# A transformer layer on one core: the first three sequences add the two halves of their context in PSUM instead of with VectorE

## The edit

For sequences 0, 1 and 2 each head takes four products of 33 and 32 columns instead of two of 65: the second and fourth of them add the low part of v onto the same 32 PSUM columns as the high part. The VectorE sum of the two parts is left out for these sequences, and the multiplication by the reciprocal reads PSUM; the reciprocal goes to a tile in SBUF. The column of ones moves from the end of `v_parts` to its front, for all sequences. With it the order of the steps of the first sequences is changed on all four engines, and `keep_warm` pairs between them go from 41 to 29. The loop over pairs and the part behind it keep their order. In the diff the order lists of ScalarE, TensorE and VectorE are cut behind their beginnings.

```diff
@@ -42,6 +42,7 @@
 J = INTER // P
 NPAIR = J // 2
 HH = NQ // 2
+DIRECT = 3
 VW = 2 * HD + 1
 SCALE = float(HD) ** -0.5
 P_SCALE = 2.0**12
@@ -117,7 +118,7 @@
 ident16 = sb("ident16", [P, P], F16)
 q_st, k_st = sb("q_st", [P, NQ // 2, S], F16), sb("k_st", [P, 2, S], F16)
 v_parts = [sb("v0_parts", [P, VW], F16), sb("v1_parts", [P, VW], F16)]
-raw_max = sb("raw_max", [P, NQ])
+raw_max, rden_sb = sb("raw_max", [P, NQ]), sb("rden_sb", [P, NQ])
 w_norm, w_bound, bound = sb("w_norm", [P, C]), sb("w_bound", [P, C, B]), sb("bound", [P, 1])
@@ -213,6 +214,10 @@
     return roped[:, 0:NQ].rearrange("p (i r) d -> p i r d", i=2)
+def summed_on_pe(t):
+    return isinstance(t, int) and t < DIRECT
 def qkv_bank(t):
     return mlp_bank[0] if second(t) else bank_a[:]
@@ -239,6 +244,8 @@
 def rden_of(t, i):
+    if summed_on_pe(t):
+        return rden_sb[:, HH * i:HH * i + HH]
     return head_bank(t, i)[:, 512 - HH:512]
@@ -308,9 +315,9 @@
         wait(pool, qkv_done, t + 1)
         if not second(t):
             wait(pool, ctx_mm, 2 if isinstance(t, int) and t == 2 else 2 * t)
-        nc.gpsimd.tensor_tensor(parts[:, 0:HD], v, zeros[:], ALU.add).then_inc(v_step, 1)
+        nc.gpsimd.tensor_tensor(parts[:, 1:1 + HD], v, zeros[:], ALU.add).then_inc(v_step, 1)
         wait(pool, v_step, t + 1)
-        nc.gpsimd.tensor_tensor(parts[:, HD:2 * HD], v, parts[:, 0:HD], ALU.subtract).then_inc(v_done, 1)
+        nc.gpsimd.tensor_tensor(parts[:, 1 + HD:VW], v, parts[:, 1:1 + HD], ALU.subtract).then_inc(v_done, 1)
     def scales():
         pool.wait_ge(unscale_done, 1)
@@ -371,19 +378,19 @@
     rstd1_of(0, 0)
     rstd1_of(1, 1)
     qk_low(0)
-    v_unscales()
     split_v(0)
     qk_low(1)
+    v_unscales()
     rstd1_of(2, 0)
-    split_v(1)
+    rstd1_of(3, 1)
     mlp_scales(0)
-    mlp_scales(1)
-    rstd1_of(3, 1)
-    split_v(2)
-    rope_sum(2)
     mlp_invs(0)
     o_unscales()
+    split_v(1)
+    rope_sum(2)
+    mlp_scales(1)
     mlp_invs(1)
+    split_v(2)
     qk_low(2)
     rstd2_of(0, 0)
     rstd2_of(1, 1)
...
@@ -577,83 +584,83 @@
         nc.scalar.activation(wo_hi[:], wo_sb[:], ACT.Copy, scale=mlp_scale[:, 2:3]).then_inc(o_w_hi, 1)
+    load_sin()
     qkv_weight_high()
     square1(0, 0, None)
     qkv_weight_norms()
-    load_sin()
     norm1_high(0, 0, None)
     norm1_high(1, 1, None)
     square1(1, 1, None)
     rope_tables()
     qkv_out(0, 0)
-    load_exp()
+    norm1_high(2, 0, 1)
+    square1(2, 0, 1)
     qk_high(0)
     qkv_out(1, 1)
+    square1(3, 1, 1)
     k_out(0)
     q_out(0)
-    norm1_high(2, 0, 1)
+    load_exp()
     qk_high(1)
-    square1(2, 0, 1)
     exps(0, 0)
-    exps(0, 1)
-    square1(3, 1, 1)
-    p_high(0, 0)
     k_out(1)
     q_out(1)
+    p_high(0, 0)
+    exps(0, 1)
...
@@ -848,10 +855,15 @@
         wait(pe, v_done, t + 1)
         wait(pe, p_lo_done, 2 * t + i + 1)
+        v = v_parts[second(t)]
         for h in range(HH):
+            sums = head_bank(t, i)[:, h * VW:(h + 1) * VW]
             for k, part_of_p in enumerate((pT_hi, pT_lo)):
-                mm = nc.tensor.matmul(head_bank(t, i)[:, h * VW:(h + 1) * VW], part_of_p[:, HH * i + h],
-                                      v_parts[second(t)][:], start=(k == 0), stop=(k == 1))
+                if summed_on_pe(t):
+                    nc.tensor.matmul(sums[:, 0:1 + HD], part_of_p[:, HH * i + h], v[:, 0:1 + HD], start=(k == 0), stop=False)
+                    mm = nc.tensor.matmul(sums[:, 1:1 + HD], part_of_p[:, HH * i + h], v[:, 1 + HD:VW], start=False, stop=(k == 1))
+                else:
+                    mm = nc.tensor.matmul(sums, part_of_p[:, HH * i + h], v[:], start=(k == 0), stop=(k == 1))
         mm.then_inc(ctx_mm, 1)
     def turn_context(t, mid):
@@ -955,76 +967,72 @@
     bound_sum()
     first_warm(SPARE["before_qkv"])
     project_qkv(0, 0)
+    ada_scale(1)
     project_qkv(1, 1)
-    ada_scale(1)
     keep_warm(5)
     turn_qk(0)
     keep_warm(4)
     scores(0)
     gram(0)
-    keep_warm(2)
+    turn_qk(1)
     turn_probs(0, 0)
-    turn_qk(1)
     spread_tops(0)
+    scores(1)
     project_qkv(2, 0)
     gram(1)
-    scores(1)
+    turn_probs(0, 1)
+    context(0, 0)
+    keep_warm(9)
+    context(0, 1)
+    turn_probs(1, 0)
     spread_tops(1)
-    turn_probs(0, 1)
-    keep_warm(9)
-    turn_probs(1, 0)
-    context(0, 0)
-    context(0, 1)
-    keep_warm(2)
     turn_probs(1, 1)
-    keep_warm(4)
+    turn_context(0, True)
+    keep_warm(3)
     context(1, 0)
-    turn_context(0, True)
-    keep_warm(2)
     context(1, 1)
     project_out(0, True)
     turn_context(1, True)
     project_out(1, True)
     turn_qk(2)
-    keep_warm(4)
+    project_qkv(3, 1)
     scores(2)
     turn_x2(0, 0, None)
-    project_qkv(3, 1)
+    turn_x2(1, 1, None)
+    keep_warm(2)
+    turn_probs(2, 0)
     keep_warm(6)
-    turn_probs(2, 0)
-    turn_x2(1, 1, None)
-    keep_warm(3)
     turn_probs(2, 1)
     mlp_piece(0, 0, True)
...
@@ -1209,16 +1217,21 @@
         heads_ps = head_bank(t, i)[:, 0:HH * VW].rearrange("p (h w) -> p h w", w=VW)
         wait(dve, ctx_mm, 2 * t + i + 1)
         wait(dve, ctx_done, 2 * (t - 1) + i + 1)
-        nc.vector.reciprocal(rden_of(t, i).unsqueeze(2), heads_ps[:, :, 2 * HD:VW]).then_inc(rden_done, 1)
-        nc.vector.tensor_reduce(ctx_sum[:, half], heads_ps[:, :, 0:2 * HD].rearrange("p h (k d) -> p h d k", k=2), AX.X,
-                                ALU.add).then_inc(ctx_summed, 1)
+        nc.vector.reciprocal(rden_of(t, i).unsqueeze(2), heads_ps[:, :, 0:1]).then_inc(rden_done, 1)
+        if not summed_on_pe(t):
+            nc.vector.tensor_reduce(ctx_sum[:, half], heads_ps[:, :, 1:VW].rearrange("p h (k d) -> p h d k", k=2), AX.X,
+                                    ALU.add).then_inc(ctx_summed, 1)
     def normalise(t, i):
         half = slice(HH * i, HH * i + HH)
         wait(dve, rden_done, 2 * t + i + 1)
-        wait(dve, ctx_summed, 2 * t + i + 1)
+        sums = ctx_sum[:, half]
+        if summed_on_pe(t):
+            sums = head_bank(t, i)[:, 0:HH * VW].rearrange("p (h w) -> p h w", w=VW)[:, :, 1:1 + HD]
+        else:
+            wait(dve, ctx_summed, 2 * (t - DIRECT) + i + 1)
         wait(dve, c_turned, t)
-        nc.vector.tensor_tensor(ctx_n[:, half], ctx_sum[:, half], rden_of(t, i).unsqueeze(2).broadcast_to([P, HH, HD]),
+        nc.vector.tensor_tensor(ctx_n[:, half], sums, rden_of(t, i).unsqueeze(2).broadcast_to([P, HH, HD]),
                                 ALU.mult).then_inc(ctx_done, 1)
     def c_low(t):
@@ -1410,103 +1423,103 @@
     bound_terms()
     qkv_weight_low()
     norm1_low(0, 0)
+    ident_half()
     unscales()
     norm1_low(1, 1)
     rope(0, 0)
     rope_sum(0)
-    ada_of(1)
-    ident_half()
     q_low(0)
     rope(1, 1)
+    ada_of(1)
     rope_sum(1)
     ada_top()
+    norm1_low(2, 0)
     row_max(0, 0)
+    q_low(1)
     row_max(0, 1)
-    q_low(1)
     gram_top(0)
-    norm1_low(2, 0)
     inv_squares(0)
     p_low(0, 0)
+    row_max(1, 0)
+    rope(2, 0)
+    o_weight_low()
+    gram_top(1)
+    row_max(1, 1)
+    p_low(0, 1)
     weight_high(0)
+    ada_scaled()
+    context_sums(0, 0)
     weight_high(1)
-    gram_top(1)
-    row_max(1, 0)
-    row_max(1, 1)
-    inv_squares(1)
-    o_weight_low()
-    p_low(0, 1)
-    rope(2, 0)
-    context_sums(0, 0)
     context_sums(0, 1)
-    p_low(1, 0)
+    weight_high(2)
     normalise(0, 0)
     normalise(0, 1)
+    inv_squares(1)
+    p_low(1, 0)
     p_low(1, 1)
     context_sums(1, 0)
     c_low(0)
     context_sums(1, 1)
     normalise(1, 0)
     normalise(1, 1)
-    weight_low(0)
+    mlp_unscales()
+    norm1_low(3, 1)
     residual(0)
     c_low(1)
-    norm1_low(3, 1)
+    norm1_low(4, 0)
+    weight_high(3)
     residual(1)
-    ada_scaled()
-    weight_high(2)
-    weight_high(3)
+    weight_low(0)
     norm2(0, 0)
     weight_low(1)
     row_max(2, 0)
     weight_low(2)
+    norm2(1, 1)
     row_max(2, 1)
-    norm2(1, 1)
+    weight_low(3)
     rope(3, 1)
-    weight_low(3)
     norm2_low(0)
     norm2_low(1)
...
```

More of the change, by code:

```diff
@@ L393, in _ @@
             split_v(3)
+            rstd2_of(2, 0)
             rope_sum(4)
-            rstd2_of(2, 0)
             qk_low(4)
             low_of_pair(0, 0)
+            low_of_pair(0, 1)
+            rstd1_of(5, 1)
+            low_of_pair(0, 2)
             split_v(4)
-            low_of_pair(0, 1)
-            low_of_pair(0, 2)
-            rstd1_of(5, 1)
             rstd2_of(3, 1)
@@ L588, in _ @@
             qkv_out(0, 0)
-            load_exp()
+            norm1_high(2, 0, 1)
+            square1(2, 0, 1)
             qk_high(0)
             qkv_out(1, 1)
+            square1(3, 1, 1)
             k_out(0)
             q_out(0)
-            norm1_high(2, 0, 1)
+            load_exp()
             qk_high(1)
-            square1(2, 0, 1)
             exps(0, 0)
-            exps(0, 1)
-            square1(3, 1, 1)
-            p_high(0, 0)
             k_out(1)
             q_out(1)
+            p_high(0, 0)
```

(85 more changed lines are left out.)

## The program it belongs to

```python
h = ada_rms(x, time_emb, ln1_w, ln1_tw)
q = (h @ Wq.T).reshape(b, s, NQ, HD).transpose(0, 2, 1, 3)     # NQ = 8, HD = 32
k = (h @ Wk.T).reshape(b, s, NKV, HD).transpose(0, 2, 1, 3)    # NKV = 1
v = (h @ Wv.T).reshape(b, s, NKV, HD).transpose(0, 2, 1, 3)
q, k = apply_rope(q, pos_ids), apply_rope(k, pos_ids)
scores = jnp.einsum('bkgsd,bktd->bkgst', qg, k) / jnp.sqrt(jnp.float32(HD))
attn = jax.nn.softmax(scores, axis=-1)
ctx = jnp.einsum('bkgst,bktd->bkgsd', attn, v)
x = res + ctx @ Wo.T
h = ada_rms(x, time_emb, ln2_w, ln2_tw)
mlp = jax.nn.silu(h @ Wg.T) * (h @ Wu.T) @ Wd.T
return x + mlp
```

## The kernel as it stood

| | before |
|---|---|
| time, median of 3 runs | 239.39 us (239.37 to 239.49) |
| the profiled execution's own time | 239.5 us |
| its span in the profile | 237.6 us |
| TensorE (PE) busy | 226.8 us (95%) |
| VectorE (DVE) busy | 187.3 us (79%) |
| ScalarE (ACT) busy | 174.6 us (73%) |
| GpSimd (POOL) busy | 101.6 us (43%) |
| granted TensorE clock | 1.00 |

### One profiled run, no edit

How to read it: one execution, slowest core, us unless ns; L and a number is a source line. 1 busy time by engine, 2 the same in 40 slices (tenths; PEclk the granted TensorE clock), 3 DMA queues, 4 the chain that set the end, 5 groups by cost and what they waited for, 6 DMA issues and landing times.

```text
span 237.6 us, 6591 instructions
## 1 busy us (share of the span) xinstructions
PE 226.8 (95%) x2338; PEld 194.7 (82%) x2338; DVE 187.3 (79%) x493; ACT 174.6 (73%) x472; POOL 101.6 (43%) x200
## 2 busy tenths in 40 slices
PE   7999879899989999999999999999999999999995
PEld 4788767777878889888888888888888888888884
DVE  2867999999987788779987898788877876885353
ACT  3959987898886879698868878787958793953341
POOL 0243472505664285507560656246542761134140
PEclk9999999999999999999999999999999999999999
DMA  6894435000001000100001000100010001000101
GB/s 194 273 400 161 153 93 175 3 0 4 1 3 44 3 0 4 46 3 0 3 3 44 1 4 3 46 0 3 1 47 4 0 3 44 3 0 1 47 1 47
DMA packets 6417, 11.08 MB, mean 47 GB/s; under 512 B 1136, under 2 KB 2032, under 8 KB 6256
## 3 DMA queue, kind: packets, MB, share of 16 engines
q1 hardware_dynamic: 5952, 10.32, 12.7%
q10 hardware_dynamic: 432, 0.34, 0.4%
HBM read 8.55 MB, written 2.10 MB: 45 GB/s over the span
## 4 chain that ended last, share of the span: by engine, by line
PE 66%; DVE 4%; issue 2%; ACT 2%; ACTq 0%
PE mlp_ps L737 16%; PE mlp_ps L738 15%; PE mlp_ps L739 15%; PE half_ps L844 4%; PE half_ps L853 3%; PE half_ps L835 3%; ACT probs L490 1%; PE bank_b L737 1%; PE bank_a L739 1%; PE bank_a L738 1%; PE bank_a L737 1%; PE mlp_ps L889 1%; PE bank_a L865 1%; PE bank_b L818 1%; PE bank_b L739 1%
## 5 line engine op out<-in xcount | busy, mean ns | idle before, releaser
L737 PE MATMUL mlp_ps<-h_hi,wgu_hi 128*128 128x256 f16 x256 | 70.0, 274 | 1.0 <-issue 0.8
L739 PE MATMUL mlp_ps<-h_hi,wgu_lo 128*128 128x256 f16 x256 | 69.8, 273 | 0.0
L738 PE MATMUL mlp_ps<-h_lo,wgu_hi 128*128 128x256 f16 x256 | 69.8, 273 | 0.0
L358 POOL TENSOR_TENSOR m_lo<-wgu_sb,m_hi 128x512 f16<-128x512 f32 x31 | 36.4, 1174 | 38.1 <-ACT m_hi L540 38.1
L490 ACT ACTIVATE probs<-half_ps,minus_max,unscale 128x128 f32<-128x128 f32 x120 | 45.0, 466 | 3.7 <-DVE minus_max L1198 3.6
L737 PE MATMUL mlp_ps<-wd_hi,m_hi 128*128 128x256 f16 x128 | 35.0, 274 | 0.3 <-POOL m_lo L358 0.3
L738 PE MATMUL mlp_ps<-wd_lo,m_hi 128*128 128x256 f16 x128 | 34.9, 273 | 0.0
L739 PE MATMUL mlp_ps<-wd_hi,m_lo 128*128 128x256 f16 x128 | 34.9, 273 | 0.0
L535 ACT ACTIVATE wgu_sb<-mlp_ps,gate_scale 128x512 f32<-128x512 f32 x32 | 21.9, 686 | 11.3 <-PE mlp_ps L739 11.3
L737 PEld LDWEIGHTS mlp_ps<-h_hi,wgu_hi 128*128 128x128 f16 x256 | 25.0, 98 | 6.3 <-issue 1.3
L1318 DVE SCALAR_TENSOR_TENSOR wgu_sb<-wgu_sb,mlp_ps 128x512 f32<-128x512 f32 x32 | 21.8, 680 | 7.7 <-ACT wgu_sb L535 7.7
(11 more groups left out here) (174 smaller groups left out, 542.5 us busy)
## 6 DMA issues: line engine op xcount, KB each, us to landing
wgu_sb<-in_wgu_dram SPq DMA_DIRECT2D x2, 1024.0 KB, 9.0
xT_sb<-in_xT_dram SPq DMA_DIRECT2D x7, 256.0 KB, 3.0
x_sb<-in_x_dram SPq DMA_DIRECT2D x7, 256.0 KB, 4.6
out_dram<-x_sb SPq DMA_DIRECT2D x7, 256.0 KB, 2.0
wd_sb<-in_wd_dram SPq DMA_DIRECT2D x1, 1024.0 KB, 11.9
tw_sb<-in_tw_dram SPq DMA_DIRECT2D x2, 256.0 KB, 3.6
wqkv_sb<-in_wqkv_dram ACTq DMA_DIRECT2D x1, 320.0 KB, 3.9
x_sb<-in_x_dram SPq DMA_DIRECT2D x2, 128.0 KB, 3.0
```

Of the source, the lines that this page charges most:

```text
L358: nc.gpsimd.tensor_tensor(m_lo[:, 2 * q:2 * q + 2], act_m[q % 2], m_hi[:, 2 * q:2 * q + 2], ALU.subtract).then_inc(m_lo_done, 1)
L737: nc.tensor.matmul(out_ap, a_hi, b_hi, start=first, stop=False)
L738: nc.tensor.matmul(out_ap, a_hi, b_lo, start=False, stop=False)
L739: return nc.tensor.matmul(out_ap, a_lo, b_hi, start=False, stop=last)
```

## Measured

The edit saved 0.98% of the run time.

| | before | after |
|---|---|---|
| time, median | 239.49 us (11 executions, 239.15 to 240.07) | 237.1 us (11 executions, 236.35 to 239.99) |
| ratio after to before | | 0.9902 (95% interval 0.9877 to 0.9928) |
| the profiled execution's time and span | 239.5 us, 237.6 us | 238.44 us, 236.6 us |
| mean granted TensorE clock in that span | 1.00 | 0.993 |

The changed kernel is 1% faster, but its times lie far apart. Every execution comes with the mean granted clock of its span, and the times go by it: five executions of the changed kernel had 1.00 (full clock, 2.4 GHz) and took 236.35 to 236.69 us, the others had 0.971 to 0.999 and took 237.1 to 239.99 us. An execution more than 1.5% above the fastest of its kernel counts as slow and is left out of the ratios; the changed kernel has one, at 239.99 us.

What follows compares the result with a forecast made beforehand. Prediction: TensorE bounds from about 75 us, VectorE before the MLP. 239.4 us, less 2.35 us for six VectorE sums, plus 0.75 us for leakage, gives 237.8 us, range 236.2 to 239.5 us.

Steps and rivals of the forecast that it cites:

- TensorE bounds from about 75 us on, so the time moves only by how much earlier the first MLP pieces get done.: From about 75 us: TensorE, busy 49.84 of 50 us in 100 to 150 us, bounds; that part is unchanged.
- VectorE bounds before the MLP, since it is busy for all of 30 to 35 us.: Before the MLP: VectorE busy all 5.00 us of 30 to 35 and 55 to 60; TensorE 4.42 and 4.43.
- The six sums give 2.35 us, less 0.5 to 1 us.: VectorE's list before the MLP: six sums of 0.39 us removed, 2.35 us, less 0.5 to 1 us leaking to other engines' waits.
- That the multiplication would not suffer from its operands changing places: VectorE's multiplications: sums now from PSUM and reciprocals from SBUF, the other way round than before, taken as free.
- The new order is worth a few tenths either way.: First sequences: the new order should move weight splitting nearer to where it is needed, a few tenths either way.
- 48 more products cost 1.5 to 3 us of TensorE, which has room.: TensorE's context products: 48 more cost about 1.5 to 3 us; 24 fewer products on zeros give back 3.1 us.
- TensorE or VectorE may stand at the head of its list for a result that now comes later, 1.5 us each.: Rival, new order: one or two waits of 1.5 us beyond the saving, about 240.3 us; chance of slower 0.15.

Runs made afterwards that it cites:

- one stop of TensorE filled: Changed kernel with 7 more keep_warm pairs between turn_x2(0) and turn_x2(1), where TensorE stood for 1.6 us; 237.25 us, ratio to before 0.9912.
- the sum alone: Kernel before with the four products per head and no VectorE sum for sequences 0 to 2, order lists and keep_warm pairs unchanged; 240.24 us, ratio 1.0026.
- the order alone: Changed kernel with the sum left on VectorE for all sequences (two products of 65 columns), its 29 keep_warm pairs kept; 239.16 us, ratio to before 0.9996.
- two stops filled: Changed kernel with 7 more keep_warm pairs before the second turn of x2 and 5 before the second output projection; 237.9 us, ratio to before 0.9918.

## Looking back

### Why the time fell by 1%, and which steps of the prediction held

The main cause: the new order saves time by itself, and it makes VectorE's sums count, which in the old order were worth nothing. The four combinations:

| | VectorE adds the halves | added in PSUM |
|---|---|---|
| old order, median | 239.41 us | 240.24 us |
| old order, at a mean clock of 1.00 (executions) | 239.37 us (18) | 239.62 us (2) |
| new order, median | 239.16 us | 237.1 us |
| new order, at a mean clock of 1.00 (executions) | 237.94 us (1) | 236.49 us (5) |

At full clock the gain is 2.9 us. Profiles place it, counted from VectorE's first row maximum in the kernel before and in the changed kernel with one stop of TensorE filled, whose profile kept a clock of 1.00. The first MLP product came after 25.79 us and 24.68 us, 1.1 us earlier. The MLP of the second pair began after 54.06 us and 51.16 us, 2.9 us earlier.

The first 1.1 us are mostly the sums. In the new order the low half of sequence 1's context began after 16.29 us with VectorE's sums, 15.38 us without them, and 16.45 us with VectorE's reductions put back as idle work; in the old order it began after 16.48 us with them and 16.55 us without. All these moments lie ahead of any fall of the clock in the middle. The other 1.8 us are the order's: the stretch from the first MLP product of the first pair to that of the second took 28.27 us before, 28.36 us with the sum alone, 26.50 us with the order alone and 26.48 us with both and one stop filled.

**"TensorE bounds from about 75 us on, so the time moves only by how much earlier the first MLP pieces get done."** This held. TensorE was busy for 49.84 us of 100 to 150 us before and 49.81 us after, and the MLP of the second pair began earlier by 2.9 us, as much as the time fell at full clock.

**"VectorE bounds before the MLP, since it is busy for all of 30 to 35 us."** This step failed. VectorE was busy because its list had something to do at every moment, not because that work held the next stage. Without the two sums of sequence 0, its last low half of sequence 1's probabilities began at the same moment, at 31.92 us against 31.93 us: ScalarE's eight exponentials (2.89 us from 27.39 us) set it before, and TensorE's longer context products added 0.3 us with the sum in PSUM. Freed time turned into waits of VectorE for TensorE (0.7 us) and ScalarE (0.5 and 0.2 us).

**"The six sums give 2.35 us, less 0.5 to 1 us."** The number held only in the new order. There VectorE's reductions, put back alone, cost 1.5 us at full clock (238.01 us, two executions 0.9 us apart, against 236.49 us), where the forecast had 1.35 to 1.85 us. In the old order they were worth nothing. The 2.35 us also count too much: a sum lasts 0.39 us, but VectorE's next instruction starts 0.31 to 0.34 us behind its start, so six are 1.9 to 2.0 us of its list. That the multiplication would not suffer from its operands changing places held: 275 ns for 277 ns.

**"The new order is worth a few tenths either way."** Mis-sized. At a mean clock of 1.00 the new order alone took 237.94 us, 1.4 us under before, in a single execution, and the stretch above is 1.8 us shorter by it. The forecast took it for a place of the weight splits only. It also brings sequence 1's row maximum forward by 1.56 us, ahead of the splits of the weights, and ScalarE's exponentials by 2.0 us, so that VectorE's work becomes what holds. The engines' lists run in order: the page "PSUM — Partial Sum Buffer" of the Trainium skill, section "Engine vs sequencer instructions", calls ScalarE's and VectorE's queues strict FIFO. The trace agrees: with the sum alone, VectorE stands for 0.19 us ahead of a low half of the probabilities, and the weight split that stands behind it in the list does not fill that time.

**"48 more products cost 1.5 to 3 us of TensorE, which has room."** The room was nearly there: the kernel with the products and VectorE's reductions took between nothing and 0.4 us more than the one with VectorE's sums and without the products (238.01 and 237.94 us at full clock, 239.56 and 239.16 us by the medians). The price was too high. Products of 33 and 32 columns start about 25 ns apart, so 48 are about 1.2 us, and those of 65 columns start 30 ns apart. The page "TensorE: Matmul & The Clock Gate" of the Trainium skill, section "Wait — 56ns, not 53.3ns?", says that starts never come closer than about 25 ns however few the columns; these products agree.

**"TensorE or VectorE may stand at the head of its list for a result that now comes later, 1.5 us each."** A wait of that size came, though not in that way: TensorE stood for 1.6 us ahead of the second turn of the MLP's input, but that input came 1.9 us earlier than before, and the list had nothing between the two turns. With the stop filled by products on zeros the turn began at the same moment, 21.1 us behind the first row maximum.

What the prediction did not have at all is the clock. The changed kernel took 236.49 us (median of five) at a mean clock of 1.00 and 237.1 to 239.99 us in the other six executions. In the profile with a fall, 0.50 for about 3 us from 40.3 us on, the first MLP product came 1.0 us later than in the profile with one stop filled and no fall. With the order alone the fall took the kernel from 237.94 us (one execution) to 239.14 us (median of six at 0.993). What sets it off is not shown. In the changed kernel it came at the end of the 1.6 us stop, but with the order alone it came at 37.5 us, ahead of that stop. With two stops filled none of six executions had the mean of 0.993, but three had 0.978, of which only one is known to be a fall at the start, and the median was 237.9 us.

So the forecast of 237.8 us met 237.1 us partly by luck. It had 1.6 us for the sums, which is about what they gave in this order (1.5 us), but for a reason that fails in the old one. It had nothing for the order, which gave 1.4 us, and nothing for the clock, which took 0.6 us of it back at the median.

What stays open: that the earlier row maximum and exponentials are what makes the sums count is read from the timelines, and no run moved them alone; how the order's 1.8 us divide among its many moved steps, of which no run changed one alone; what starts a fall of the clock; and whether the sum in PSUM makes falls rarer (5 of 11 executions of the changed kernel had a mean clock of 1.00, and 3 of 20 of the two kernels in the new order with VectorE's sums or reductions).

### What to carry to other kernels

An engine that is 100% busy in a stretch is not therefore what holds it: find the instruction whose result the next stage needs, and ask whether it waited for its own operand. If that operand comes late from another engine, work taken away ahead of it is given back as a wait, and the operand must be brought forward first. Time a change of work and a change of order in all four combinations, because one can be worth nothing without the other. Compare executions at the same granted clock, and not only medians: here the clock hid the whole gain of the order.

### What the runs showed of the hardware

The granted clock of TensorE fell to 0.50 for about 3 us in the middle of three profiles. In the changed kernel it fell at 40.3 us, just behind a stop of 1.6 us, in a stretch (35 to 40 us) in which TensorE was busy 3.02 of 5 us. With VectorE's reductions put back it fell at about 41.5 us, again just behind a stop of 1.6 us, with 3.20 of 5 us busy. With the order alone it fell at 37.5 us, while products ran, behind stops of 1.15 and 0.47 us, with TensorE busy 1.88 us of 34 to 37.5 us; a stop of 1.35 us up to 42.25 us was followed by no fall. The kernel before kept its clock in its profile, with stops of 0.95 and 0.47 us between 34 and 38 us.

The same program does not do so in every execution: a mean clock of 1.00 was seen in 5 of 11 of the changed kernel. A mean of 0.986 came up in 17 of 50 executions of the kernel before and cost 0.6 us (239.95 against 239.37 us). A profile with that mean, of the old order with the sum in PSUM, shows TensorE at half speed for some 7 us at the start of the program, and the first row maximum of VectorE only 0.5 us later than in the kernel before. The fall in the middle is shorter and cost 1.2 us with the order alone: there and in the changed kernel work that VectorE and ScalarE wait for runs in it, as the turn of the probabilities, 1.06 us for 0.66 us.
